# Layer statistics taken a step sooner, scatters a step later, and the first attention's preparation one slot sooner

### Which function is being tuned?

```python
h = _layernorm(x) * (1 + ca) + sa
x = x + ga * _L0_attn_ref(h, ...)          # rotary, causal softmax, 16 heads of 8
h = _layernorm(x) * (1 + cb) + sb
x = x + gb * _L0_ffn_ref(h, ...)           # top 2 of 8 experts, gelu
h = _layernorm(x) * (1 + ca1) + sa1
x = x + ga1 * _L1_attn_ref(h, ...)         # 16 heads, difference of two softmaxes, rms norm
h = _layernorm(x) * (1 + cb1) + sb1
x = x + gb1 * _L1_ffn_ref(h, ...)          # top 1 of 8 experts, capacity N / 8, relu
```

### What was edited?

The statistics of the first norm (VectorE) and its `rstd` (GpSimd) are computed for row i+3 in the middle of step i instead of for row i+2 at the start of it; the normalised rows XN (ScalarE) are written in slot 0 instead of slot 1. In layer 0 the transposes of XN, the products for queries, keys and values, the rotary products, and the split into bf16 parts each move one slot sooner on PE, DVE and ACT; in layer 1 these stay in their slots. The scatters move from step i for row i-2 (end) to step i+1 (row i-3): in layer 0 two at the start and two behind `rstd`, in layer 1 both at the start with the copies that fill their rows. H2 gets three buffers for it. In layer 1 the gather is issued a step sooner, the weighing moves from slot 9 to slot 1 and the combination from slot 9 to slot 2. Each layer has one more step at its end, and the hardware loop covers 21 of a layer's steps instead of 27.

```diff
@@ -166,7 +166,7 @@
         YG = sb("YG", [P, QB, D])
-        H2 = sb("H2", [P, QB, D])
+        H2 = sb("H2", [P, BUFS, QB, D])
         H2T = sb("H2T", [P, T])
@@ -319,7 +319,7 @@
         block = ctx.enter_context(nc.Block())
-        loop_first, loop_steps = 2, (NB - 4) // 3 * 3
+        loop_first, loop_steps = 6, (NB - 9) // 3 * 3
         attn_w = ["Wq", "Wk", "Wv", "Wo"]
@@ -329,15 +329,16 @@
                     step(i + r, (loop_first + r) % 3)
-            for i in range(loop_first + loop_steps, NB + 2):
+            for i in range(loop_first + loop_steps, NB + 3):
                 step(i, i % 3)
...
             if not isinstance(i, int):
-                return True, True, True, True, True
-            return i + 2 < NB, 0 <= i + 1 < NB, 0 <= i < NB, 0 <= i - 1 < NB, 0 <= i - 2 < NB
+                return True, True, True, True, True, True
+            return (i + 2 < NB, 0 <= i + 1 < NB, 0 <= i < NB, 0 <= i - 1 < NB, 0 <= i - 2 < NB,
+                    0 <= i - 3 < NB)
 
...
@@ -459,8 +460,8 @@
                                      ).then_inc(c_w, 16)
-                    if s1 and L:
-                        load_gb(i + 3)
+                    if L:
+                        load_gb(i + 4)
                     if s5 and L:
@@ -503,6 +504,7 @@
                     load_gb(0)
+                    load_gb(1)
                 steps(sp, step)
@@ -602,10 +604,10 @@
                 def step(i, ph):
-                    s1, s2, s3, s4, s5 = stages(i)
+                    s1, s2, s3, s4, s5, s6 = stages(i)
                     for s in range(SLOTS):
                         if s == 0 and L == 1 and isinstance(i, int) and i == -2:
-                            weigh(i + 2)
+                            weigh(0)
                         if s4 and s < GROUPS[L] // 4:
@@ -627,8 +629,8 @@
 
-                    s1, s2, s3, s4, s5 = stages(i)
-                    if s1 and s == 1:
+                    s1, s2, s3, s4, s5, s6 = stages(i)
+                    if s1 and s == 0:
                         b = i + 2
@@ -638,10 +640,10 @@
                         wait(act, e_h2T, L, b - 1)
-                        wait(act, e_gx if L else e_sc, L, b - 1)
+                        wait(act, e_gx if L else e_sc, L, b - 3)
                         for q in range(QB):
-                            normed(H2[:, q, :], b, q, 1).then_inc(e_h1.sem, 1)
-                    if s1 and s == 1 + L:
+                            normed(H2[:, (ph + 1) % 3, q, :], b, q, 1).then_inc(e_h1.sem, 1)
+                    if s1 and s == 2 * L:
 
@@ -668,12 +670,12 @@
                         nc.scalar.activation(H2T[:, :], MI[:, 0:T], ACT.Copy).then_inc(e_h2t.sem, 1)
-                    if s1 and s == 4 - L:
+                    if s1 and s == 3:
 
...
                         nc.scalar.activation(PARTS[:, 0, :], QK[:, :], ACT.Copy).then_inc(e_split.sem, 1)
-                    if s == 9 and L == 1 and (not isinstance(i, int) or i + 3 < NB):
+                    if s == 1 and L == 1 and (not isinstance(i, int) or i + 3 < NB):
                         weigh(i + 3)
@@ -682,7 +684,7 @@
                         nc.scalar.activation(dst, src, ACT.Exp).then_inc(e_wexp.sem, 1)
-                    if s1 and s == 5 - L:
+                    if s1 and s == 4:
 
...
@@ -907,20 +909,20 @@
                             turn_out(2 * s + 1)
-                        if s1 and s == 1 + L:
+                        if s1 and s == 2 * L:
                             bank_free()
...
                             uses(e_hT, i + 2)
-                        if s1 and s == 2 + L:
+                        if s1 and s == 1 + 2 * L:
                             bank_free()
...
                             uses(e_qk if L else e_cos, i + 2)
-                        if s1 and s == 3 and L == 0:
+                        if s1 and s == 2 and L == 0:
                             bank_free()
@@ -930,10 +932,10 @@
                             for q in range(QB):
-                                m = nc.tensor.transpose(MI[:, P * q:P * q + P], H2[:, q, :], IDF)
+                                m = nc.tensor.transpose(MI[:, P * q:P * q + P], H2[:, (ph + 1) % 3, q, :], IDF)
                             m.then_inc(e_h2T.sem, 1)
                             uses(e_h2t, i - 2)
-                        if s1 and s == 4 + L:
+                        if s1 and s == 3 + 2 * L:
                             bank_free()
...
@@ -1259,11 +1261,12 @@
 
-                    s1, s2, s3, s4, s5 = stages(i)
-                    if L and s == 9 and (not isinstance(i, int) or i + 3 < NB):
-                        combine(i + 3, k)
-                    if s1 and s == 0 and L <= k < 2 + L:
-                        stats(i + 2, 0, e_x2 if L else None, e_stats, e_aggr, e_xn, k - L)
+                    s1, s2, s3, s4, s5, s6 = stages(i)
+                    if not isinstance(i, int) or i + 3 < NB:
+                        if L and s == 2:
+                            combine(i + 3, k)
+                        if (s, k) in ((4, 0), (4, 2)) if L else (s, k) in ((2, 2), (3, 2)):
+                            stats(i + 3, 0, e_x2 if L else None, e_stats, e_aggr, e_xn, int((s, k) in ((4, 2), (3, 2))))
                     if s5 and (s, k) in ((0, 3), (1, 2)):
@@ -1278,21 +1281,21 @@
                                         ALU.add).then_inc(e_ss.sem, 1)
-                    if s1 and L == 0 and s in (2, 3) and k == 1:
+                    if s1 and L == 0 and s in (1, 2) and k == 1:
 
                         b = i + 2
...
-                    if s1 and L == 0 and (s, k) == (4, 1):
+                                                   BQK[:, 2 * (s - 1) + k:2 * (s - 1) + k + 1], tab[k],
+                                                   ALU.add, ALU.mult).then_inc((e_cos if s == 1 else e_sin).sem, 1)
+                    if s1 and L == 0 and (s, k) == (3, 1):
                         b = i + 2
@@ -1300,7 +1303,7 @@
                                             [P, QB, 16, 8]), ALU.add).then_inc(e_v.sem, 1)
-                    if s1 and (s, k) == (5, 0 if L else 3):
+                    if s1 and (s, k) == ((5, 0) if L else (4, 3)):
 
@@ -1490,6 +1493,8 @@
                         combine(0, k)
+                for part in range(2):
+                    stats(0, 0, e_x2 if L else None, e_stats, e_aggr, e_xn, part)
                 steps(dve, step)
@@ -1577,12 +1582,11 @@
                 def step(i, ph):
-                    s1, s2, s3, s4, s5 = stages(i)
-                    if s1:
-
-                        b = i + 2
-                        wait(pool, e_xn, L, b - 1, own=w_pool)
-                        rstd(b, 0, e_aggr, e_veps, e_rstd)
+                    s1, s2, s3, s4, s5, s6 = stages(i)
+                    if s6 and L:
+                        rows_out(i - 3, ph)
+                    if s6 and L == 0:
+                        tokens_out(i - 3, ph, 0)
                     if s5:
@@ -1624,12 +1628,11 @@
                         wait(pool, e_mb, L, b, own=w_pool)
-                        g.tensor_tensor(H2[:, :, :], H2[:, :, :],
-                                        MB[:, 2, :].unsqueeze(1).to_broadcast([P, QB, D]), ALU.mult
+                        h2 = H2[:, (ph + 1) % 3, :, :]
+                        g.tensor_tensor(h2, h2, MB[:, 2, :].unsqueeze(1).to_broadcast([P, QB, D]), ALU.mult
                                         ).then_inc(e_h1c.sem, 1)
                         wait(pool, e_h1c, L, b, own=w_pool)
-                        g.tensor_tensor(H2[:, :, :], H2[:, :, :],
-                                        MB[:, 3, :].unsqueeze(1).to_broadcast([P, QB, D]), ALU.add
+                        g.tensor_tensor(h2, h2, MB[:, 3, :].unsqueeze(1).to_broadcast([P, QB, D]), ALU.add
                                         ).then_inc(e_h2.sem, 1)
@@ -1660,8 +1663,13 @@
                                         ).then_inc(e_ao.sem, 1)
-                    if s1 and L:
-                        gather(i + 3)
+                    if not isinstance(i, int) or i + 3 < NB:
+                        wait(pool, e_xn, L, i + 2, own=w_pool)
+                        rstd(i + 3, 0, e_aggr, e_veps, e_rstd)
+                    if s6 and L == 0:
+                        tokens_out(i - 3, ph, 1)
+                    if L:
+                        gather(i + 4)
                     if s4:
@@ -1673,29 +1681,34 @@
                                             ).then_inc(e_x1.sem, 1)
-                    if s5:
-                        b = i - 2
-                        if L:
-                            wait(pool, e_gate2, L, b, own=w_pool)
-                            wait(pool, e_sc, L, b - 1, own=w_pool)
-                            wait(pool, e_gb1, L, b, own=w_pool)
-                            gall = GALL[:, bass.ds(b * QB, QB)].unsqueeze(2).to_broadcast([P, QB, D])
...
-                        wait(pool, e_slot, L, b, own=w_pool)
-                        for q in range(QB):
-                            for k in range(1 if L else 2):
```

(51 more changed lines are left out.)

### What did one profiled run look like?

One profiled execution on the slowest core, in us unless ns is written; L12 is line 12 of the kernel. 1 busy time (PEld: TensorE's weight loads), 2 busy tenths in 40 slices (PEclk: granted clock), 3 DMA queues, 4 the chain that ended last, 5 costly groups with the idle time before them and its releaser, 6 DMA issues.

```text
span 2699.3 us, 62804 instructions
## 1 busy us (share of the span) xinstructions
PE 2026.5 (75%) x16390; PEld 1284.1 (48%) x16391; DVE 1710.9 (63%) x4514; ACT 1366.2 (51%) x2969; POOL 1313.9 (49%) x1808
## 2 busy tenths in 40 slices
PE   3667777777777739997687788888778887878644
PEld 2445454545454439996244444444444444444322
DVE  3566666666666532221787877887787788788322
ACT  1345454544444414443376666666667666666511
POOL 1144444444444431111255666666566666665646
PEclk6799888988899969998698999999999999999867
DMA  6122222222222123442221222222122222212133
GB/s 177 48 67 66 70 60 75 59 76 59 75 60 75 43 67 123 123 123 74 65 63 48 76 69 61 62 70 74 47 76 69 62 61 70 69 49 56 51 117 126
DMA packets 172297, 199.53 MB, mean 74 GB/s; under 512 B 32158, under 2 KB 135918, under 8 KB 172016
## 3 DMA queue, kind: packets, MB, share of 16 engines
q1 hardware_dynamic: 157680, 165.87, 21.6%
q0 software_dynamic: 14336, 30.50, 3.6%
HBM read 120.11 MB, written 79.27 MB: 74 GB/s over the span
## 4 chain that ended last, share of the span: by engine, by line
PE 34%; issue 20%; POOL 13%; DVE 12%; ACT 9%; DMA 4%; SPq 2%; ACTq 1%; POOLq 1%; DVEq 1%
PE CS L842 5%; PE OB L859 5%; PE CS L1031 5%; PE AB L820 5%; PE AB L1019 3%; ACT PT L706 3%; POOL xs L1695 3%; POOL RSTD L1570 2%; DVE MX L1348 1%; POOL QK L1641 1%; ACT PARTS L688 1%; POOL RES L1644 1%; DVE KM L1330 1%; PE CS L1019 1%; PE MI L920 1%
## 5 line engine op out<-in xcount | busy, mean ns | idle before, releaser
L1348 DVE TENSOR_REDUCE MX<-AB 128x2 f32<-128x512 f32 (+1 forms) x1408 | 934.2, 682 | 361.9 <-PE AB L820 198.5
L706 ACT ACTIVATE PT<-CS 128x512 f32<-128x512 f32 x1408 | 761.3, 600 | 186.5 <-PE CS L842 146.1
L842 PE MATMUL CS<-QS,KM 128*128 128x256 bf16 (+1 forms) x3072 | 552.4, 275 | 60.1 <-ACT PT L706 57.9
L820 PE MATMUL AB<-KM,QS 96*128 96x512 bf16 x1024 | 412.4, 415 | 54.2 <-DVE MX L1348 32.9
L842 PEld LDWEIGHTS CS<-QS,KM 128*128 128x128 bf16 x3072 | 285.5, 104 | 242.3 <-ACT PT L706 101.6
L859 PE MATMUL OB<-PT,VB 128*32 128x256 f32 (+1 forms) x6144 | 391.6, 373 | 0.0
L859 PEld LDWEIGHTS OB<-PT,VB 128*32 128x32 f32 x6144 | 162.9, 110 | 163.0 <-issue 89.8
L1670 POOL TENSOR_TENSOR X<-X,YG 128x256 f32 (+1 forms) x64 | 54.0, 843 | 303.8 <-DVE YG L1317 303.8
L820 PEld LDWEIGHTS AB<-KM,QS 96*128 96x128 bf16 x1024 | 104.2, 102 | 188.8 <-DVE MX L1348 127.5
L713 ACT ACTIVATE TOK<-MI 128x144 f32<-128x144 f32 x192 | 55.9, 291 | 263.0 <-PE MI L883 262.5
L1651 POOL TENSOR_TENSOR RMS<-RMS,NHALF 128x32 f32<-128x32 f32 x32 | 174.3, 5448 | 5.4 <-POOL RMS L1649 5.0
(11 more groups left out here) (265 smaller groups left out, 3773.1 us busy)
## 6 DMA issues: line engine op xcount, KB each, us to landing
parts_dram<-PARTS SPq DMA_DIRECT2D x192, 128.0 KB, 2.0
QS<-parts_dram SPq DMA_DIRECT2D x384, 64.0 KB
MB<-mod_dram SPq DMA_DIRECT2D x64, 320.0 KB, 3.3
xs<-KM SPq DMA_DIRECT2D x32, 385.0 KB, 3.3
KU<-parts_dram SPq DMA_DIRECT2D x64, 192.0 KB
KM<-xs SPq DMA_DIRECT2D x71, 128.0 KB, 2.1
ys<-OT SPq DMA_DIRECT2D x71, 128.0 KB, 1.7
KU<-parts_dram SPq DMA_DIRECT2D x64, 128.0 KB
```

The lines of the kernel that those rows point to most:

```text
L706: nc.scalar.activation(PT[:, (2 * G + kb) % 4, g0 * w:g1 * w], CS[n % 3][:, :], ACT.Exp).then_inc(e_exp.sem, 1)
L820: mm(bank[:, :].rearrange("p (j t) -> p j t", j=2), QS[0:ROWS, o, c, q * P:q * P + P], KM[0:ROWS, o, j:j + 2, c, :], start=True, stop=True ...
L842: x = mm(CS[n % 3][:, g * w:g * w + w], KM[:, o, j, c, kb * P:kb * P + P], QS[:, o, c, T - w:T], start=(g == 0), stop=bool(L), skip_group_ ...
L1348: v.tensor_reduce(dst, src, AX.X, ALU.max).then_inc(e_amax.sem, 1)
```

### What were the times without the change?

| quantity | value |
|---|---|
| time, median of 3 (lowest to highest) | 2706.49 us (2700.65 to 2710.45) |
| profiled execution | 2701.13 us, span 2699.3 us |
| TensorE matmul busy | 2026.5 us, 75% |
| VectorE busy | 1710.9 us, 63% |
| ScalarE busy | 1366.2 us, 51% |
| GpSimd busy | 1313.9 us, 49% |
| mean granted TensorE clock | 0.89 |
| chain that ended last, by engine | PE 34%, issue 20%, POOL 13%, DVE 12%, ACT 9%, DMA 4% |

### What was expected?

The prediction took a loop of latency to bound layer 0, with no engine full. 124 + 47 - 15 = 156 us gave 2550 us, between 2475 and 2650, faster by over 0.3% with 0.88.

### Faster or slower?

Run time went up by 1.1%.

| kernel | median | runs |
|---|---|---|
| before | 2703.57 us | 4 (2693.1 to 2710.45) |
| after | 2733.0 us | 4 (2726.31 to 2735.27) |

The ratio is 1.0108, 95% interval 1.0069 to 1.0147: slower by about 29 us, where 156 us faster was forecast. The profiled execution has a span of 2724.5 us, 25.2 us more than before.

What follows compares the result with a forecast made beforehand.

Steps and rivals of the forecast that it cites:

- The step that failed: Layer 0: the earlier preparation keeps the gain of 4 us a step from being lost later in the step.
- The term of layer 0: Layer 0: scatters and deviation leave the path to XN; 4 us a step, 124 us over some 31 steps.
- The term of layer 1: Layer 1: shorter way to XN, no slot 9 wait for gathered rows; 1.5 us a step, 47 us in all.
- The term of 15 us: Extra step at each layer's end and GpSimd's scatters ahead of the second norm: a cost of some 15 us.
- The counter-case: Both layers: slot 0 TensorE stalls and scatters delaying second norm take back 5 us a step; near 2725 us; slower: 0.08.

### Why was the prediction wrong?

The forecast was 2550 us, made of 124 us from layer 0 and 47 us from layer 1, less 15 us for the longer end and for scatters ahead of the second norm. Measured were 2733.0 us against 2703.6, slower by 1.1%.

**The main cause.** In layer 0 the preparation of queries and keys (the normalised rows XN, their transposes, the products, the rotary multiplies), one slot sooner, was put in front of the second norm of another row (the norm ahead of the experts, whose rows are H) on engines that run their lists strictly in order. With the preparation's slots put back and everything else of the change kept, the kernel took 2565.9 us, so the sooner slots cost 167 us. Of these, 119 us hang on one order on VectorE: the aggregation of the second norm (its statistics made into mean and variance) stood at slot 1 behind the rotary multiply, which must wait for XN, its transposes, the scaling and the product. With only this norm's four short instructions, two for statistics and two for aggregation, moved ahead of the multiply, the kernel took 2613.8 us. The chain through the delay is seen in the trace after the change: multiply at 519.82 us, aggregation at 520.23, deviation on GpSimd to 522.6, ScalarE's normalisation at 522.8, GpSimd's multiply and add on it, and only then the sum QK of the rotary parts, at 525.63, which GpSimd has behind them in its list. ScalarE stands for the second norm and for QK with its exponentials behind (27.7 and 39.7 us in 400 us, where the kernel before had none and 6.6). The Trainium skill ("TensorE: Matmul & The Clock Gate", section "Architectural detail: the array is 16× 32×32, not 1× 128×128") says that ScalarE and VectorE take their queues strictly first in, first out; this case's trace agrees: the aggregation, whose statistics were finished at 513.0 us, starts at 520.23, right behind the multiply.

**The step that failed** is the one by which the earlier preparation keeps the gain of 4 us a step from being lost later in the step. It was the opposite: it cost 167 us, and with the whole change the step of layer 0 in the loop took 32.5 us on average, where it had taken 27.1. That a thing is done sooner was read as slack won; what it displaces in each engine's list was not looked at. The list of before had the second norm's aggregation, its deviation and H ahead of the rotary multiply, and this order was what kept QK, the split and the exponentials in time.

**The clock** made a part of it. With the preparation sooner, the granted clock over layer 0 fell from 0.88 to 0.79. Before, it was at the lower level (0.50) once a step, behind TensorE's stand at the head of the step: up to 2.5 us for the masked keys. After, that slow stretch is longer (8.5 us on average where it was 6.1), and a second one, 5.1 us on average, comes in the middle, behind the new waits of 0.8 us for H and 1.6 us for the exponentials. The rotary chain's first links fall into the first: the products for queries and for keys take 1.06 us each instead of 0.59. Eleven products a step that nothing reads, put ahead of the two waits at the head, took no wait of ScalarE away and left the second slow stretch, and the kernel fell from 2733.0 to 2649.0 us with the clock at 0.91. So at least 84 us of the time after the change were the lower clock. The same filling in the kernel before raised its clock from 0.88 to 0.98, and the kernel took 15 us more (3 us of it in layer 0 by the timelines): there the clock was not on the path. The Trainium skill ("TensorE: Matmul & The Clock Gate", section "What's actually happening") says that the engine's default is the gated clock and that activity releases it; the trace agrees that the clock follows the idle time: the lower level held for 170 of 400 us after the change, and for 75 with the idle time at the head filled. Moving the second norm ahead of the multiply also took away the second slow stretch (112 of 400 us at the lower level, mean 0.86), so its 119 us may be in part clock; how much is clock alone and how much waiting alone stays open, and no kernel had both that order and the filling.

**The rest** of the sooner slots' cost, 48 us (2613.8 to 2565.9), I first put on the split, which waits 3.4 us a step for QK. Putting the split back as well gave 2619.7 us, no gain: refuted. What the trace still shows there is TensorE's wait for XN in slot 0, 1.2 us a step, about 38 us over 31 steps, and none with the old slots; and a clock of 0.85 in layer 0 against 0.89. That these are the remainder fits in size but neither was tried alone.

**The term of layer 0** was too large even without this. The reasoning that the scatters and the deviation lay on the path was right: with the slots left alone, the sooner statistics and later scatters are worth 57 us (2622.5 us with layer 0 wholly as before, 2565.9 us with them), 1.8 us a step where 4 were forecast. By the timelines layer 0 was 40 us shorter than in the kernel before, 1.3 us a step. ScalarE's wait for the first norm and TensorE's for XN went, and TensorE's wait for the masked keys and for the DMAs stayed, 42.5 us in the 400 us at the old slots.

**The term of layer 1** was too small: 81 us (2703.8 to 2622.5 us with only layer 1 changed) where 47 were forecast. TensorE's wait for the exponentials, 46.1 us in 900 us or 2.0 us a step, went to 0.9 us when ScalarE no longer stood for XN ahead of them, and the clock rose from 0.94 to 0.97 in the same 900 us. I had taken TensorE's other work in slots 0 and 1 to hide a part. In layer 1 none of the preparation's products were moved, and there the change won. Which of layer 1's moves brings how much was not tried: statistics, gather and weighing, and scatters changed together. The step of 41.2 us that the term was read from was one of the longest; in the loop they took 38.1 to 41.4.

**The term of 15 us** was in part seen: from the last XN of layer 0 to the first of layer 1 it took 4.3 us more (400.8 against 396.5), and behind the last XN of layer 1 4.8 us more. No run shows what the scatters ahead of the second norm cost.

**The counter-case** that was named, both layers losing 5 us a step to stalls at slot 0 and to scatters delaying the second norm (2725 us), came near the time for partly other reasons. The stall at slot 0 exists (1.2 us a step). What delayed the second norm was the rotary multiply and not in the main the scatters: they stayed in place in the kernel of 2565.9 us, where ScalarE waited 4.1 us for that norm in 400 us. And layer 1 won. That the time came near 2725 us is chance.

### What carries over to other kernels?

Moving a chain sooner on in-order engines moves it ahead of something: before the gain is counted, list for each engine what now stands behind the first instruction of it that can wait, and whether another chain needs that. Price such a change in parts: here one part was worth +81 us, one +57 and one -167, and the sum said only "1% slower". A wait that disappears at one engine is no gain until the step gets shorter; taking the split's 3.4 us wait away gave nothing.

### What did the runs show of the hardware that was not expected?

The clock fell behind idle stretches of TensorE that were short. After the change, from 400 to 800 us of layer 0, the longest lasted 2.4 us (for the masked keys), the others 1.6 us and less, several to a step. In one step the clock was at 0.50, the 1.2 GHz level, from 509 us, still inside the 2.4 us wait, to 519 us, across the 1.2 us wait for XN and the products behind it. XN's transposes took 448 ns each in that kernel, and 300 ns with the idle time at the head filled. Behind the waits of 0.8 and 1.6 us the clock was at 0.50 again from 530 to 536 us.

The same step of layer 0 took from 27.0 to 34 us. The first row is a step in the straight code ahead of the hardware loop, the second one in the loop, both after the change:

```profile
226.00:253.00 27.00, 20.02 (x175) 12.70 (x177) 18.10 (x56) 12.65 (x28) 13.36 (x20) 0.94 0.27 68
349.00:383.00 34.00, 24.98 (x174) 15.55 (x177) 20.01 (x59) 12.76 (x29) 13.02 (x20) 0.75 0.20 55
```

Both hold the same work (175 and 174 matmuls, 28 and 29 instructions of ScalarE). The clock is not all of the difference. In the first TensorE stood 1.4 us for the masked keys and not at all for H, in the second 2.0 to 2.4 and 0.8 us. And at an equal clock of 0.94 the filled kernel's steps took 26.7 to 26.9 us in the straight code and 28.2 to 29.0 us in the loop. Why the loop's steps are longer there is open.

Adding eleven products a step made one kernel 84 us faster, and another, whose clock rose about as much (by 0.10 against 0.12), 15 us slower: in these two a low clock cost time only where TensorE was what the chain ran through.
